# Moving one low half, two low halves and a split norm in a transformer sandwich kernel on one core

### What does this kernel compute?

```python
x = x + layernorm(retention(layernorm(x)))      # q, k, v 128x128, decay 0.96875
def ffn(x):                                     # D_IN 128, D_HID 512, ternary weights with a scale per output
    h = silu(tlin(x, w1)) * tlin(x, w2)
    h = gelu(tlin(h, h1))
    h = gelu(tlin(h, h2))
    return tlin(h, w3)
x = x + layernorm(ffn(layernorm(x)))
```

### What does the change do?

In `body`, VectorE computes `x2T_lo` between the statistics of the last layer's output (`ffn_token_stats`) and their aggregation (`variances`), where it came after both. In `without_attention`, GpSimd computes the low halves `ha_lo` of blocks 0 and 1, which VectorE computed, and VectorE's `ffn_bias` moves from behind `ha_low(ahead1, 2)` to behind the first `silu_times`. In `last_body`, ScalarE normalizes the output of tile 13 in two pieces of two chunks with a `gelu` between them, and GpSimd's residual for it comes after one more low half.

```diff
@@ GpSimd, without_attention
                 inverse_root(behind, 3)
+                ha_low(ahead1, 0)
+                ha_low(ahead1, 1)
                 gelu_low(tile, 0, 2)
@@ GpSimd, last_body
                 gelu_low(tile, 0, 1)
+                gelu_low(tile, 1, 1)
                 residual2(before(behind))
-                gelu_low(tile, 1, 1)
                 gelu_low(tile, 2, 1)
@@ ScalarE
-            def ffn_normed(tile):
+            def ffn_normed(tile, chunks=range(CHUNKS)):
                 wait(act, ln_bias, count(tile))
                 wait(act, result_done, count(before(tile)))
-                for c in range(CHUNKS):
+                for c in chunks:
                     last = nc.scalar.activation(ffn_n[:, c, :], ps_ffn[:, chunk(c)], ACT.Identity,
                                                 bias=neg_mr[:, 1, c:c + 1], scale=rstd[:, 3, c:c + 1])
-                last.then_inc(ffn_n_done, 1)
+                if CHUNKS - 1 in chunks:
+                    last.then_inc(ffn_n_done, 1)
@@ ScalarE, last_body
                 gelu(tile, 0, 1)
-                ffn_normed(before(behind))
-                for m in range(1, K):
-                    gelu(tile, m, 1)
+                ffn_normed(before(behind), (0, 1))
+                gelu(tile, 1, 1)
+                ffn_normed(before(behind), (2, 3))
+                gelu(tile, 2, 1)
+                gelu(tile, 3, 1)
                 ffn_scaled(behind)
@@ VectorE, body
-                ffn_stats(behind)
+                ffn_token_stats(behind)
                 x2T_low(ahead1)
+                variances(behind, 3)
@@ VectorE, without_attention
                 silu_gate(ahead1, 0)
                 silu_times(ahead1, 0)
+                ffn_bias(behind)
                 silu_gate(ahead1, 1)
                 silu_times(ahead1, 1)
-                ha_low(ahead1, 0)
                 silu_gate(ahead1, 2)
                 silu_times(ahead1, 2)
-                ha_low(ahead1, 1)
+
+                dve.wait_ge(ha_lo_done, count(ahead1, K, 2))
                 ha_low(ahead1, 2)
-                ffn_bias(behind)
                 silu_gate(ahead1, 3)
                 silu_times(ahead1, 3)
                 ha_low(ahead1, 3)
```

### What did one profiled run look like?

One profiled execution on the slowest core, in us unless ns is written; L12 is line 12 of the kernel. 1 busy time (PEld: TensorE's weight loads), 2 busy tenths in 40 slices (PEclk: granted clock), 3 DMA queues, 4 the chain that ended last, 5 costly groups with the idle time before them and its releaser, 6 DMA issues.

```text
span 444.4 us, 8096 instructions
## 1 busy us (share of the span) xinstructions
PE 435.0 (98%) x2272; PEld 363.1 (82%) x2272; DVE 362.2 (81%) x1073; ACT 324.3 (73%) x589; POOL 265.6 (60%) x226
## 2 busy tenths in 40 slices
PE   8999999999999999999999999999999999999994
PEld 8778878888888888888888888888888888888773
DVE  6877978899888889888897988889888887786725
ACT  4675877777777787677877777787777777766864
POOL 4655675467675656767465576646657664535453
PEclk9999999999999999999999999999999999999999
DMA  8200013111121211112121111212111120100011
GB/s 294 99 0 26 1 49 96 49 53 53 43 93 47 95 47 48 47 48 94 47 95 47 48 47 47 95 47 89 49 48 51 47 97 1 34 15 1 1 47 52
DMA packets 25447, 25.38 MB, mean 57 GB/s; under 512 B 3152, under 2 KB 19920, under 8 KB 25168
## 3 DMA queue, kind: packets, MB, share of 16 engines
q1 hardware_dynamic: 24720, 24.63, 16.7%
q10 hardware_dynamic: 704, 0.47, 0.4%
HBM read 16.92 MB, written 4.24 MB: 48 GB/s over the span
## 4 chain that ended last, share of the span: by engine, by line
PE 86%; DVE 4%; ACT 3%; issue 2%; POOL 1%; POOLq 0%; DVEq 0%; ACTq 0%
PE ps_h L1257 48%; PE ps_z L1257 18%; PE ps_att L1229 3%; PE ps_att L1218 3%; PE ps_z L1187 3%; PE ps_att L1207 3%; PE ps_att L1220 2%; PE ps_att L1197 2%; PE ps_z L1168 2%; PE ps_att L1168 1%; DVE gate L863 1%; DVE h_a L871 1%; ACT h_g L587 1%; ACT ha_hi L575 1%; DVE ha_lo L788 0%
## 5 line engine op out<-in xcount | busy, mean ns | idle before, releaser
L587 ACT ACTIVATE h_g<-ps_h,scales 128x512 f32<-128x512 f32 x127 | 87.3, 688 | 59.6 <-PE ps_h L1257 59.1
L1257 PE MATMUL ps_h<-ha_hi,w_hi 128*128 128x512 f32 x256 | 102.0, 398 | 0.1
L1257 PE MATMUL ps_h<-hb_hi,w_hi 128*128 128x512 f32 (+1 forms) x256 | 101.6, 398 | 0.0
L1257 PE MATMUL ps_h<-ha_lo,w_hi 128*128 128x512 f32 x256 | 100.2, 392 | 0.5 <-DVE ha_lo L788 0.5
L1257 PE MATMUL ps_h<-hb_lo,w_hi 128*128 128x512 f32 (+1 forms) x256 | 99.4, 389 | 0.0
L380 POOL TENSOR_TENSOR hc_lo<-h_g,hc_hi 128x512 fp32r<-128x512 f32 x47 | 61.4, 1306 | 48.4 <-DVE ha_lo L788 26.2
L380 POOL TENSOR_TENSOR hb_lo<-h_g,hb_hi 128x512 fp32r<-128x512 f32 x48 | 60.8, 1282 | 23.8 <-ACT hb_hi L589 16.2
L374 POOL TENSOR_TENSOR rstd<-var_eps,neg_half 128x4 f32<-128x4 f32 x45 | 45.5, 1011 | 34.6 <-DVE var_eps L785 32.8
L788 DVE TENSOR_TENSOR ha_lo<-h_a,ha_hi 128x512 fp32r<-128x512 f32 x59 | 50.9, 863 | 9.6 <-ACT ha_hi L575 8.1
L569 ACT ACTIVATE tanh_z<-ps_z,half_s 128x512 f32<-128x512 f32 x63 | 43.4, 689 | 19.6 <-PE ps_z L1257 19.3
L1257 PEld LDWEIGHTS ps_h<-ha_hi,w_hi 128*128 128x128 f32 x256 | 48.1, 188 | 11.4 <-ACT ha_hi L575 0.5
(11 more groups left out here) (189 smaller groups left out, 814.8 us busy)
## 6 DMA issues: line engine op xcount, KB each, us to landing
rows_all<-rows SPq DMA_DIRECT2D x12, 512.0 KB, 3.6
x_late<-x SPq DMA_DIRECT2D x15, 256.0 KB, 2.4
out<-result SPq DMA_DIRECT2D x15, 256.0 KB, 2.6
x_in<-in_x SPq DMA_DIRECT2D x14, 256.0 KB, 2.8
xT<-in_xT SPq DMA_DIRECT2D x12, 256.0 KB, 3.0
w_raw<-in_ffn_w SPq DMA_DIRECT2D x2, 1024.0 KB, 8.9
w_raw<-in_ffn_w SPq DMA_DIRECT2D x1, 512.0 KB, 5.9
x_third<-in_x SPq DMA_DIRECT2D x1, 256.0 KB, 6.1
```

The costliest lines, as they stand in the source:

```text
L587: nc.scalar.activation(h_g[m][:], ps_h[m % 2][:], ACT.Gelu, scale=s_m).then_inc(done, 1)
L1257: return nc.tensor.matmul(out, w, half if exact else half.bitcast(F32), start=start, stop=stop)
```

### How fast was the old version?

| what | value |
|---|---|
| time, median of 3 runs | 446.48 us (446.45 to 446.77) |
| the profiled execution: time, span | 446.5 us, 444.4 us |
| mean granted TensorE clock | 0.998 of full speed |
| busy: TensorE matmul (PE) | 435.0 us, 98% |
| busy: VectorE (DVE) | 362.2 us, 81% |
| busy: ScalarE (ACT) | 324.3 us, 73% |
| busy: GpSimd (POOL) | 265.6 us, 60% |
| chain that ended last | PE 86%, DVE 4%, ACT 3%, issue 2%, POOL 1% |

### What happened to the run time?

Change in run time: -0.51%.

The kernel with the change takes 443.88 us (median of 8 runs, 443.22 to 445.43), against 446.62 us before in the same comparison (8 runs, 446.27 to 447.05). The ratio is 0.9949, with a 95% interval of 0.994 to 0.9958, so it is faster by 0.4 to 0.6%. The difference of the medians is 2.74 us; the ratio stands for 2.3 us. Five of the eight runs after lie between 443.2 and 443.9 us and three at 445.3 to 445.4 us; the profiled execution (443.81 us) is of the first group, none of the second was profiled, and why there are two is open.

A forecast was written before the change was run, and what follows sets the result against it. TensorE, busy for 98% of the span, was taken to bound the kernel. Gains of 1.0 + 0.7 + 0.3 = 2.0 us on its path gave 444.5 us, between 443.6 and 445.9 us.

The forecast's parts named there:

- The loop: In five loop tiles the first gated matmul waits about 0.2 us for x2T_lo; moving it early wins about 1.0 us.
- Tile 14: With neg_mr early and two low halves on GpSimd, block 3's gate starts 0.9 us sooner; counted as 0.7 us.
- The norm in two pieces: In tile 15, splitting the norm on ScalarE lets the second gelu end early enough for TensorE: 0.3 us.
- the tail follows TensorE: The tail behind TensorE's own path was claimed to follow TensorE; no size of its own was given.
- The way to a slower time: Loop variance beside GpSimd's second subtraction delays scores, TensorE 0.1 us in 12 tiles; last gains lost: 447.7 us; slower 0.06.

### Why was the prediction right, and its terms too small?

The main cause of the measured gain is that VectorE's small instructions no longer stand, held up by GpSimd, in front of a low half for which TensorE is waiting. It acts in the loop, where TensorE's distances from its first last-layer product in one tile to that in the next (the intervals) fell by 1.56 us in all, and once more in tile 14, where 0.76 us of the 1.32 us came with the early bias alone. The prediction was 444.5 us with a range of 443.6 to 445.9; the time is 443.88 us. The forecast sum of 2.0 us was too small for TensorE's sequence, which shrank by 2.88 us. In the profiled execution a start-up that was 0.40 us longer, which the change does not touch, took part of that back; that the time came nearer to the forecast than the terms did is luck, since this start-up lay anywhere from 56.0 to 56.8 us in the eight profiled kernels.

- The loop, forecast at 1.0 us by letting TensorE no longer wait for `x2T_lo`: the mechanism held, the size was too small. With only `x2T_lo` moved, the 13 intervals fell from 341.16 to 339.57 us and the kernel took 445.0 us against 446.8. With `x2T_lo` moved only past the variance instruction, and still behind the aggregation, they fell to 339.60 us, the same. So taking this one instruction of four columns out of the way is enough; it took 1.13 us beside a GpSimd subtraction and takes 0.29 us undisturbed. With `x2T_lo` pushed further back, behind `norm`, the first gated matmul of a loop tile still started 0.13 us after its end, as in the kernel before, and the sum of the intervals grew by 1.03 us. The term was mis-sized because it counted five idle gaps of 0.2 us from the list of waits. These five intervals shrank by 0.26 to 0.32 us, 1.42 us together: in the loop tile whose interval shrank by 0.26 us, the first gated matmul started 0.24 us sooner after the outer products than before. Four more intervals shrank by 0.02 to 0.07 us, 0.19 us together, and stand in no row of that list.
- Tile 14, forecast at 0.7 us by an early bias and two low halves on GpSimd: in the whole change the four starts around the last low half took 1.07 us where they took 1.95, a gain of 0.88 us. With the bias moved ahead alone, the interval fell from 28.24 to 27.48 us, 0.76 us. The two low halves on GpSimd alone gave 0.19 us, because the bias still ended together with a GpSimd subtraction, at 416.61 and 416.60 us. With the bias early, the last low half ends 1.57 to 1.58 us after the layer's first product whether VectorE makes two more low halves (418.69 against 417.11 us) or not (417.27 against 415.70 us). From the early bias alone to the whole change the interval falls by another 0.56 us, and the undivided norm, which the whole change splits, accounts for 0.51 us of that. So the trace leaves the offload no visible part in the whole change. The change without it was not run, so this is read and not shown.
- The norm in two pieces, forecast at 0.3 us: alone it gave 0.36 us. Beside the early bias it is worth more, since with the bias alone the undivided norm cost 0.51 us.
- That the three parts alone add up to 1.31 us (0.76 + 0.19 + 0.36), beside the 1.32 us of the whole, is therefore partly chance: the first two share the same wait, and the third grows when the first is mended.
- That the tail follows TensorE: from the last layer in tile 15 to the end it took 18.80 us before and 18.88 us after, so it did. Inside, two differences of about 0.4 us cancel. VectorE's last full low half started 0.36 us sooner in both kernels where GpSimd made two low halves and in no other; in the same two, the end came 0.3 to 0.4 us later behind the last results (2.4 us before, 2.4 to 2.6 us in the other runs, 2.7 to 2.8 us there). Neither has a cause that these runs show.
- The way to a slower time, a late state chain behind a waiting VectorE, did not occur. `x2T_lo` started 0.03 us behind `x2T_hi`'s end (325.53 against 325.50 us), the variance took 0.66 us instead of 1.13, and the state update still waited for TensorE's outer products.

### What carries over to other kernels?

When the bounding engine waits for one large instruction of another engine, look at the small ones in front of it, and compare their durations with the same instruction elsewhere: here one of four columns took 1.13 us in one place and 0.29 us in another, so most of it was a wait in disguise, and moving it behind the large one cost nothing. Measure a gain of tenths by the distance between the same instruction in successive tiles; it separated parts that the times of single runs could not. When several waits follow each other on one path, look whether the next one grows when the first is removed, as the norm's did here, from 0.34 to 0.51 us.

### What did the runs show of the hardware?

VectorE's four-column instructions that read and write SBUF alone (`var_eps`, `norm`, `neg_mr`) took 0.15 to 0.29 us undisturbed. Beside a GpSimd subtraction of 512 columns they lasted until it ended: 0.33 to 1.40 us in the kernel before and 0.47 to 1.18 us in the kernel after, and wherever both ends could be read they ended 0.01 to 0.03 us behind GpSimd's. Gates and `x2T_lo`, with an operand in PSUM, kept their 0.68 us beside the same work. The Trainium skill, "SBUF — State Buffer", section "Who interferes with whom", says that a VectorE instruction with two SBUF inputs and a GpSimd instruction that reads SBUF, or a VectorE instruction in a two-port mode and any GpSimd instruction, exclude each other for a whole instruction, and that a VectorE instruction with at most one SBUF input outside those modes does not contend. The traces here agree for `norm` and `neg_mr`, which have two SBUF inputs, beside the subtractions, down to the two instructions that end at 416.61 and 416.60 us, and for the gates and `x2T_lo`. Whether `var_eps`, with one tensor from SBUF, ran in a two-port mode, no run here shows. Beside another GpSimd instruction the traces differ: `norm` started 0.44 us into GpSimd's four-column `pow`, which is recorded with 1.01 us and reads SBUF too, and took 0.14 us. These are the two in the kernel before:

```profile
66.07 0.14 DVE L893 SCALAR_TENSOR_TENSOR norm<-mean_var,norm 128x4 f32<-128x4 f32 x1
...
65.63 1.01 POOL L374 TENSOR_TENSOR rstd<-var_eps,neg_half 128x4 f32<-128x4 f32 x1
```

So it was the large subtraction that held the small instructions here, and not whatever GpSimd was doing. GpSimd was slowed as well: the same subtraction took 1.29 us alone and 1.42 to 1.53 us where VectorE had two-input work of 512 columns in SBUF beside it.
